# A bias by a square of ones in chunk 47, LoRA of both batches in one product, later extras, ten warm-up products

**Profile.** How to read it: one execution, slowest core, us unless ns; L and a number is a source line. 1 busy time by engine, 2 the same in 40 slices (tenths; PEclk the granted TensorE clock), 3 DMA queues, 4 the chain that set the end, 5 groups by cost and what they waited for, 6 DMA issues and landing times.

```text
span 388.6 us, 5899 instructions
## 1 busy us (share of the span) xinstructions
PE 384.4 (99%) x1718; PEld 317.0 (82%) x1718; DVE 324.3 (83%) x515; ACT 263.2 (68%) x478; POOL 84.6 (22%) x152
## 2 busy tenths in 40 slices
PE   8999999999999999999999999999999999999997
PEld 4878888888888888888888888888888888888886
DVE  4978899899899888888978888998897867898764
ACT  6677667767777666675677667566676666777645
POOL 0446212211311221221131113112211122211000
PEclk9999999999999999999999999999999999999999
DMA  5931212312222232231231113222211111200005
GB/s 189 333 116 55 68 42 68 101 50 68 88 63 67 62 116 67 73 105 42 68 82 42 40 40 89 90 67 62 62 40 43 41 54 47 64 16 16 13 16 201
DMA packets 19856, 28.84 MB, mean 74 GB/s; under 512 B 2672, under 2 KB 9456, under 8 KB 19824
## 3 DMA queue, kind: packets, MB, share of 16 engines
q1 hardware_dynamic: 19248, 27.73, 23.2%
q10 hardware_dynamic: 576, 0.73, 0.6%
HBM read 26.36 MB, written 2.10 MB: 73 GB/s over the span
## 4 chain that ended last, share of the span: by engine, by line
PE 92%; DMA 3%; SPq 3%; POOL 1%; issue 1%; ACT 0%; DVE 0%; ACTq 0%; POOLq 0%
PE gate L913 11%; PE gate L914 11%; PE gate L915 11%; PE acc L913 11%; PE acc L914 11%; PE acc L915 11%; PE up_odd L914 4%; PE up_odd L915 4%; PE up_odd L913 4%; PE up_even L914 4%; PE up_even L913 4%; PE up_even L915 4%; DMA gu_raw<-w_gate_up 2%; DMA x<-xT 1%; SPq L318 1%
## 5 line engine op out<-in xcount | busy, mean ns | idle before, releaser
L417 ACT ACTIVATE gelu<-gate 128x512 f32<-128x512 f32 x96 | 58.2, 607 | 49.8 <-PE gate L915 49.8
L357 POOL TENSOR_TENSOR gu_raw<-gu_raw 128x256 f32<-128x256 f32 x47 | 34.9, 742 | 260.3 <-DVE h_low L661 237.3
L913 PE MATMUL gate<-xb_high,gu_high 128*128 128x512 f32 x194 | 75.6, 390 | 0.2 <-ACT gelu L417 0.2
L915 PE MATMUL gate<-xb_low,gu_high 128*128 128x512 f32 x194 | 75.5, 389 | 0.0
L914 PE MATMUL gate<-xb_high,gu_low 128*128 128x512 f32 x194 | 75.5, 389 | 0.0
L913 PE MATMUL acc<-h_high,dn_high 128*128 128x512 f32 x192 | 74.9, 390 | 0.0
L914 PE MATMUL acc<-h_high,dn_low 128*128 128x512 f32 x192 | 74.8, 390 | 0.0
L915 PE MATMUL acc<-h_low,dn_high 128*128 128x512 f32 x192 | 74.7, 389 | 0.0
L667 DVE TENSOR_TENSOR gate<-gate,t 128x512 f32<-128x512 f32 x47 | 32.9, 699 | 31.7 <-ACT p L451 31.7
L632 DVE TENSOR_TENSOR gu_low<-gu_raw,gu_high 128x896 fp32r<-128x896 f32 (+1 forms) x49 | 52.8, 1080 | 0.4
L402 ACT CAST gu_high<-gu_raw 128x896 fp32r<-128x896 f32 x47 | 45.3, 964 | 1.4 <-POOL gu_raw L360 1.4
(11 more groups left out here) (164 smaller groups left out, 671.2 us busy)
## 6 DMA issues: line engine op xcount, KB each, us to landing
gu_raw<-w_gate_up SPq DMA_DIRECT2D x48, 256.0 KB, 2.8
dn_raw<-w_down SPq DMA_DIRECT2D x48, 128.0 KB, 2.0
g<-mix SPq DMA_DIRECT2D x16, 256.0 KB, 2.9
x<-xT SPq DMA_DIRECT2D x2, 512.0 KB, 7.0
outT<-y SPq DMA_DIRECT2D x4, 256.0 KB, 2.0
x<-xT ACTq DMA_DIRECT2D x2, 256.0 KB, 4.2
x<-xT SPq DMA_DIRECT2D x2, 256.0 KB, 4.6
m<-masks SPq DMA_DIRECT2D x1, 512.0 KB
```

Source lines behind the costliest of these rows:

```text
L357: step(pool.tensor_tensor(gu_raw[:, s, E1:E3 + 1, :], gu_raw[:, s, U1:G0 + 1, :], gu_raw[:, s, U0:U0 + 1, :].to_broadcast([P, 2, P]), ALU. ...
L417: act.activation(gelu[:, t, :], (bank_x, bank_z)[t][:], ACT.Gelu_apprx_tanh).then_inc(gelu_done[t], 1)
L913: pe.matmul(out, w_high, v_high, start=start, stop=False, skip_group_check=True)
L915: return pe.matmul(out, w_high, v_low, start=False, stop=stop, skip_group_check=True)
```

**Starting point.**

- median of three runs: 390.41 us
- profiled execution: its own time, its span: 390.39 us, 388.6 us
- busy: TensorE, VectorE, ScalarE, GpSimd: 99%, 83%, 68%, 22%
- chain that ended last: TensorE, DMA, queue of SyncE: 92%, 3%, 3%
- TensorE's waits, by the waits view: 0.9, 0.4 and 0.2 us, once each
- nine warm-up products: 0.93 to 4.95 us
- granted clock: 9 in each of the 40 slices
- DMA: 28.84 MB, mean 74 GB/s

**Computes.**

```python
x = x + moe(x)      # gelu(x@gate)*(x@up)@down: a shared expert and the top 2 of 8, inner size 1024
x = x + (x @ W_base.T + b_base + 2 * sum_e cond[b,e] * (x @ As[e].T) @ Bs[e].T)
x = x + (x @ (mask2 * sum_g cond[b,g] * weight2[g]).T + bias2)
x = x + (x @ (mask3 * sum_g cond[b,g] * weight3[g]).T + bias3)
```

**Change tried.** The bias is formed in chunk 47 and not in chunk 48: its term is split into high and low parts in chunk 46 and multiplied by a 128x128 square of ones, which puts the column sums on every partition; VectorE then takes the diagonal of each block of 128 with four reductions. The LoRA products of chunks 28 and 29 each take one block of 128 rows for both batches, where they took both blocks for one batch. The loads of the extras (mixtures, second batch, masks, small weights) are issued in chunk 4's turn, not chunk 3's. The weight sums of chunk 4 on GpSimd wait for one more hidden part. Ten warm-up products stand for nine.

```diff
-WARM_UP = 9
+WARM_UP = 10
-BIAS_AT = LAST
+BIAS_SPLIT_AT = 46
+BIAS_AT = 47
 # SyncE
-                if c == WS:
+                if c == WS + 1:
                     for q in range(GS):
                         load_g(q)
 ...
 # GpSimd, gate_up_sums
-                    pool.wait_ge(hl_done[1], c - PLAIN - 1)
+                    pool.wait_ge(hl_done[1], max(PLAIN, c - PLAIN - 1))
 # ScalarE, seed_y and later_layers
+                if c - 1 == BIAS_AT:
+                    act.wait_ge(bias_done, 1)
-                        operand(square(xb_high[0], A1, b), product[:, b])
+                        operand(row_block(xb_high[0], b), product[:, :, b])
+                if c == BIAS_SPLIT_AT:
+                    act.wait_ge(term_done, KT * BATCHES)
+                    operand(bias_term_high[:], bias_term[:])
 # VectorE, later_layers
-                        dve.tensor_tensor(product[:, b], free_bank(c)[:].rearrange("p (k n) -> p k n", k=KT), base[:],
-                                          ALU.add).then_inc(product_done, 1)
+                        dve.tensor_tensor(product[:, :, b], free_bank(c)[:].rearrange("p (b n) -> p b n", b=BATCHES),
+                                          base[:, b:b + 1, :].to_broadcast([P, BATCHES, HID]), ALU.add
+                                          ).then_inc(product_done, 1)
+                if c == BIAS_SPLIT_AT:
+                    operand(bias_term_low[:], bias_term[:], bias_term_high[:])
+                if c == BIAS_AT:
+                    dve.wait_ge(aux_mm, 7)
+                    dve.wait_ge(base_done, 1)
+                    for n in range(BATCHES * KT):
+                        if n:
+                            dve.wait_ge(bias_summed, n)
+                        dve.tensor_tensor_reduce(bias_row[:], free_bank(c)[:, n * P:(n + 1) * P], eye[:], 1.0, 0.0, ALU.mult,
+                                                 ALU.add, bias_sum[:, n // KT, n % KT:n % KT + 1]).then_inc(bias_summed, 1)
+                    dve.wait_ge(bias_summed, BATCHES * KT)
+                    dve.tensor_tensor(bias_out[:], bias_sum[:], bias[:, 1:2, :].to_broadcast([P, BATCHES, KT]), ALU.add
+                                      ).then_inc(bias_done, 1)
 # VectorE, after the loop
-            dve.wait_ge(aux_mm, 7)
-            for b in range(BATCHES):
-                dve.tensor_tensor(bias_out[:, b, :], free_bank(BIAS_AT)[:, b * KT:(b + 1) * KT], bias[:, 1, :], ALU.add
-                                  ).then_inc(bias_done, 1)
-            dve.wait_ge(bias_done, BATCHES)
+            dve.wait_ge(bias_done, 1)
+            dve.wait_ge(p7_done, fast(LAST))
 # TensorE, fold_products, bias_products
+                if n == 1:
+                    w = slice(b * P, (b + 1) * P)
+                    ins = three_passes(place[:].rearrange("p (b n) -> p b n", b=BATCHES), lb_high[:, w], lb_low[:, w],
+                                       la_w_high[:], la_w_low[:], True, True)
-                for b in range(BATCHES):
-                    for m in range(KT):
-                        ins = pe.matmul(place[:, b * KT + m:b * KT + m + 1], bias_term[:, b, m * P:(m + 1) * P], ones[:],
-                                        start=b == 0 and m == 0, stop=True, skip_group_check=True)
+                whole = place[:].rearrange("p (b n) -> p b n", b=BATCHES)
+                pe.matmul(whole, ones[:], bias_term_high[:], start=True, stop=False, skip_group_check=True)
+                ins = pe.matmul(whole, ones[:], bias_term_low[:], start=False, stop=True, skip_group_check=True)
                 ins.then_inc(aux_mm, 1)
 # TensorE, later_layers
-                    pe.wait_ge(term_done, KT * BATCHES)
+                    pe.wait_ge(operand_low, 10)
```

More of the change, by code:

```diff
@@ L151, in bass_moe_lora_masked_mixtures @@
         bias_term = sb("bias_term", [P, BATCHES, HID])
-        ones = sb("ones", [P, 1])
+        bias_term_high = sb("bias_term_high", [P, BATCHES, HID], F32R)
+        bias_term_low = sb("bias_term_low", [P, BATCHES, HID], F32R)
+        bias_row = sb("bias_row", [P, P])
+        bias_sum = sb("bias_sum", [P, BATCHES, KT])
+        ones = sb("ones", [P, P], F32R)
         bias_out = sb("bias_out", [P, BATCHES, KT])
@@ L162, in square, with row_block @@
             return places[:, first + b, :].rearrange("p (k n) -> p k n", k=KT)
+        def row_block(places, m):
+            return places[:, A1:A1 + BATCHES, m * HID:(m + 1) * HID]
         LAST_R4 = X01
@@ L229, in bass_moe_lora_masked_mixtures @@
         product_done = sem("product_done")
+        bias_summed = sem("bias_summed")
         bias_done = sem("bias_done")
@@ L361, in gate_up_sums @@
                                    ).then_inc(gusum_done, 1)
-            pool.memset(ones[:], 1.0).then_inc(ones_done, 1)
+            pool.memset(ones[:].bitcast(F32), 1.0).then_inc(ones_done, 1)
             step(pool.memset(eye[:], 0.0))
@@ L568, in _ @@
             act.wait_ge(gate_done[0], LAST + 1)
-            act.wait_ge(bias_done, BATCHES)
+            act.wait_ge(bias_done, 1)
             evict(y[:, 0, :], bank_x[:], bias_out[:, 0, 1:2])
@@ L730, in later_layers @@
                         dve.wait_ge(base_done, 1)
-                        dve.tensor_tensor(product[:, b], free_bank(c)[:].rearrange("p (k n) -> p k n", k=KT), base[:],
-                                          ALU.add).then_inc(product_done, 1)
-                        operand(square(xb_low[0], A1, b), product[:, b], square(xb_high[0], A1, b))
+                        dve.tensor_tensor(product[:, :, b], free_bank(c)[:].rearrange("p (b n) -> p b n", b=BATCHES),
+                                          base[:, b:b + 1, :].to_broadcast([P, BATCHES, HID]), ALU.add
+                                          ).then_inc(product_done, 1)
+                        operand(row_block(xb_low[0], b), product[:, :, b], row_block(xb_high[0], b))
                     if c == SECOND_THIRD_AT[b]:
@@ L980, in fold_products @@
             def fold_products(n, b, place):
-                for m in range(KT):
+                if n == 1:
+                    w = slice(b * P, (b + 1) * P)
+                    ins = three_passes(place[:].rearrange("p (b n) -> p b n", b=BATCHES), lb_high[:, w], lb_low[:, w],
+                                       la_w_high[:], la_w_low[:], True, True)
+                for m in range(KT if n > 1 else 0):
                     w = slice(m * P, (m + 1) * P)
                     out = place[:, m * HID:(m + 1) * HID]
[L984 to L987, removed]
                     left, right = ((A2, R3_), (A1, A2))[n - 2]
@@ L1075, in _ @@
             for n in range(KT * HALVES - 1):
-                if n == 0:
-                    pe.wait_ge(bias_done, BATCHES)
-                else:
+                if n:
                     pe.wait_ge(final_out, n)
```

**Effect.** Run time stayed within half a per cent, down by 0.26%.

| | before | after |
|---|---|---|
| median | 390.43 us (16 runs, 389.78 to 392.06) | 389.48 us (16 runs, 389.18 to 390.11) |
| ratio | | 0.9974, 95% interval 0.9965 to 0.9983 |
| span of the profiled execution | 388.6 us | 387.6 us |
| its last product on TensorE starts | 385.66 us | 384.66 us |

A forecast was written before the change was run, and what follows sets the result against it. TensorE, busy for 99% of the span, was taken to bound the kernel; 390.41 less 0.06 (LoRA) and 0.45 (bias) gave 389.9 us, range 389.3 to 390.5.

The forecast's parts named there:

- The bias: TensorE's bias products: eight short ones costing 0.90 us give way to two taking 0.45 us, so 0.45 us is saved.
- LoRA: TensorE's LoRA products: six of 256 columns (0.71 us) become three of 512 (0.68 us), twice; 0.06 us saved.
- New work on VectorE and ScalarE makes no wait: Chunks 46 and 47: hidden(46) starts some 0.45 us later, reductions with final add take 2.0 us, yet no wait results.
- The tenth warm-up counts zero: Before TensorE's first real product: delay of perhaps 0.05 us, or 0.2 to 0.4 given back by a sooner clock; counted zero.
- "Nothing there made TensorE wait": Early load queue: loading the extras later frees it, but no TensorE wait came from there, so no saving was counted.

**Why the prediction was right in its range and too small in its size.**

The prediction was 389.9 us in a range of 389.3 to 390.5, most likely within 0.2%. It came to 389.48 us, 0.26% faster by the ratio: inside the range, but nearly twice the gain of 0.51 us that was summed, and an outcome (faster by over 0.2%) that had a chance of 0.32. The range held it by its width; the half of the gain that the sum lacks was put at nothing.

- **The bias, 0.45 predicted: right, and a few hundredths too small.** Two products of 512 columns take the place of eight short ones. The eight cost TensorE 0.81 us and some 0.14 more until the pitch was regained, where 0.09 was counted; the two cost 0.46. With the bias put back into the last pass the kernel took 390.10 us, 0.62 above the changed one, and TensorE's stream lost 0.50.
- **LoRA, 0.06 predicted: right.** In each of two chunks three products of 512 columns stand for six of 256. TensorE's lead over the kernel before grew from 0.46 to 0.51 us over the two chunks.
- **New work on VectorE and ScalarE makes no wait: right.** In chunk 46 the split took ScalarE 0.64 us and VectorE 0.68, and the hidden product there began 0.24 later against TensorE's stream, where 0.45 was expected. In chunk 47 the four reductions and the add ran from 368.41 to 369.90, 1.5 us where 2.0 was estimated, and VectorE then sat idle for 1.03. TensorE's lead stayed at 0.50 to 0.51 us from LoRA up to the bias products. Timeline of VectorE in the changed kernel, the first and last reduction, the add and the hidden product of chunk 47:

```profile
368.41 0.28 DVE L790 CUSTOM_DVE_ANT_0 bias_row<-up_even,eye 128x128 f32<-128x128 f32 x1
...
369.40 0.29 DVE L790 CUSTOM_DVE_ANT_0 bias_row<-up_even,eye 128x128 f32<-128x128 f32 x1
...
369.74 0.16 DVE L793 TENSOR_TENSOR bias_out<-bias_sum,bias 128x4 f32<-128x4 f32 x1
...
370.94 0.75 DVE L671 SCALAR_TENSOR_TENSOR hidden<-gelu,top_w,c 128x512 f32<-128x512 f32 x1 [1.03 <-ACT gelu L426]
```

- **The tenth warm-up counts zero: right for the median.** With nine in the changed kernel it took 389.38 us, and TensorE's first real product began within 0.03 us of the same time. The 0.2 to 0.4 us that a sooner clock might have given back is not seen.
- **"Nothing there made TensorE wait", said of the early queue: wrong, and this is the step that failed.** The waits view of the kernel before had this line, 0.2 us for a GELU, and the sum gave it no term:

```profile
PE gate L913 <- ACT gelu L417: 0.2, 1, 0.2
```

By start-to-start times the loss was 0.45 us, at 27.38 us. The chain of waits led from it to a load: the weights of chunk 4 were issued at 16.68 us behind the extras and landed at 23.02, GpSimd's sums of them ended at 25.87, ScalarE's copy of them stood ahead of a GELU that began at 26.74, and the product at 27.38 waited for that GELU.

The main cause of what was measured is thus two steps of about half a microsecond: 0.50 us of bias products out of TensorE's stream, and a stall of 0.45 us in chunk 3 that is gone because the extras no longer stand ahead of chunk 4's weights in SyncE's queue. For the second, with the extras moved alone in the kernel before, the trace shows 0.47 us less at that very product, and the median was 390.04 us against 390.39; the ratio of all its executions, 1.0001 (0.9989 to 1.0013), shows no gain; both kernels had some of over 391 us. With the extras put back alone in the changed kernel the median rose by 0.26 (389.74 against 389.48). So the traces show the step, and the medians bear it out in part. They give less than the traces, and one reason is seen: the stall isn't there in every execution. With the extras back early, the fastest execution (389.43 us) had late weights and no stall; the last weight sum there began 0.03 us ahead of VectorE's low part and took 0.46 us, where in the kernel before it began 0.01 ahead and took 1.41. That GpSimd's new wait or the tenth warm-up made the gain was tried and falls: without the one the changed kernel took 389.55 us, without the other 389.38.

What wasn't settled: whether an ordinary execution stalls by the late landing itself or by the meeting of GpSimd's last sum with VectorE's low part. Keeping the two apart in the kernel before gave 390.50 us against 390.39, no gain.

**What to carry to other kernels.**

On an engine that is busy for 99%, read lost time from start to start and not from its idle time: a bracket of 0.17 us hid 0.45, as large as the whole saving that had been summed. Follow every wait of the bounding engine back along the chain, however small, before saying that a load moved in a queue is worth nothing. Here the bulk loads that nobody needed soon belonged behind the small load that the next chunk needed, and a median can hold a stall that only part of the executions have.

**What the runs showed of the hardware.**

**GpSimd and VectorE hold each other up, and who waits can turn within hundredths of a microsecond.** A sum of 128x128 on GpSimd took 1.41 us where it began 0.01 us ahead of VectorE's 128x896 subtraction, which took its usual 1.08. In two other executions such a sum began 0.03 and 0.04 us ahead and took 0.46, and VectorE's subtraction 1.38 and 1.37. In the first of these GpSimd's next sum, of 128x256, began while VectorE was at work and took 1.59 us, where the kernel's 47 of that size took 0.77 in the mean. The Trainium skill, "SBUF — State Buffer", section "Who interferes with whom", says that a VectorE instruction with two SBUF inputs contends with a GpSimd instruction that reads SBUF, and that issue order decides who blocks. The traces agree that the two contend, and either one was seen to wait, by 0.95 us or by 0.30. That issue order decides they don't show: in all three GpSimd's record begins first.

**The start can run long at the lower of TensorE's two levels, and the granted clock doesn't show it.** In one profiled execution (that of the kernel before with VectorE's low part held back), with nine warm-up products and 0.57 us of idle time behind them, products of 512 columns started every 0.43 us until 9.93, which is 1.2 GHz, and every 0.23 from 10.34 on; the row of granted clock read 9 in every slice. That made its stream 1.9 us late. Timeline of TensorE:

```profile
5.52 0.77 PE L932 MATMUL gate<-xb_high,gu_high 128*128 128x512 f32 x1 [0.57 <-ACT xb_high L382]
...
9.50 0.63 PE L942 MATMUL up_even<-xb_low,gu_high 128*128 128x512 f32 x1
9.93 0.57 PE L942 MATMUL gate<-xb_low,gu_high 128*128 128x512 f32 x1
10.34 0.39 PE L942 MATMUL up_even<-xb_low,gu_high 128*128 128x512 f32 x1
10.57 0.39 PE L914 MATMUL gate<-xb_high,gu_high 128*128 128x512 f32 x1
```

Of 103 executions with nine warm-up products 13 took over 391 us, and of 49 with ten none did; but 43 of the 103, with 8 of the 13, were run at a time when no kernel with ten was, and beside the 49 it is 5 of 60. That fits a tenth product that closes the gap, but only one of the 13 was profiled, so it is not shown. Nor did the gap alone decide in the traces. Two other executions with nine and longer gaps, 0.82 and 0.97 us, had their second real product 0.30 us after the first, faster than the lower level's 0.43; their warm-ups had taken 3.59 and 3.58 us in all, where those of the late execution took 4.02. And one of four profiled executions with ten, without a gap, still began at the lower level, with 0.56 and 0.42 us from start to start.
